# Tile table held in SyncE's registers, empty rows issued before the raw weights, rows in half chunks, one bias DMA

**Profiler page.** One profiled execution on the slowest core, in us unless ns is written; L12 is line 12 of the kernel. 1 busy time (PEld: TensorE's weight loads), 2 busy tenths in 40 slices (PEclk: granted clock), 3 DMA queues, 4 the chain that ended last, 5 costly groups with the idle time before them and its releaser, 6 DMA issues.

```text
span 270.0 us, 5319 instructions
## 1 busy us (share of the span) xinstructions
PE 203.1 (75%) x1744; PEld 168.1 (62%) x1744; DVE 169.9 (63%) x520; ACT 119.6 (44%) x250; POOL 144.7 (54%) x150
## 2 busy tenths in 40 slices
PE   0389999999999894719856657739997987696152
PEld 0336969998999894515753513339896976595021
DVE  2879774551396418246888976507898778487044
ACT  2463083306001704013787552337786876485000
POOL 2069999599997300000377777401666456455440
PEclk9999999999999999785865587958999999999755
DMA  5800041350020000830011114164875764761283
GB/s 160 328 7 0 2 137 41 93 220 1 2 78 0 4 0 1 285 98 0 10 60 50 51 50 138 43 211 147 280 246 188 265 225 161 259 220 63 77 310 120
DMA packets 21498, 31.25 MB, mean 116 GB/s; under 512 B 3680, under 2 KB 11112, under 8 KB 21344
## 3 DMA queue, kind: packets, MB, share of 16 engines
q1 hardware_dynamic: 18336, 24.12, 26.6%
q0 software_dynamic: 2272, 4.69, 5.4%
q10 hardware_dynamic: 864, 2.10, 2.2%
HBM read 13.92 MB, written 6.73 MB: 77 GB/s over the span
## 4 chain that ended last, share of the span: by engine, by line
SPq 23%; PE 22%; POOL 16%; DMA 14%; DVE 13%; issue 7%; ACT 3%; ACTq 0%; DVEq 0%; POOLq 0%
POOL ar_t L328 14%; PE ps L1064 10%; SPq L405 7%; SPq L375 5%; SPq L403 5%; DMA expert_rows<-bandf 3%; PE ps L1017 3%; DMA bandf<-in_band 3%; DMA ar_qf<-rank_rows 2%; DMA xs<-expert_rows 2%; PE ps L1231 2%; DVE ar_ln L743 1%; PE ps L1091 1%; PE ps L1104 1%; POOL w2p L442 1%
## 5 line engine op out<-in xcount | busy, mean ns | idle before, releaser
L328 POOL TENSOR_TENSOR ar_t<-bandf,pwt 128x640 f32<-128x640 f32 (+1 forms) x56 | 60.3, 1116 | 13.2 <-DVE ar_ln L709 13.2
L471 POOL DMA_INDIRECT rank_rows<-ar_t,xs x39 | 38.4, 985 | 41.8 <-DVE ar_t L989 41.2
L466 POOL DMA_INDIRECT expert_rows<-ar_t,rt x32 | 31.3, 977 | 47.3 <-DVE ar_t L905 38.5
L1064 PEld LDWEIGHTS ps<-ar_x,ar_t 128*128 128x128 f32 x480 | 54.4, 190 | 1.7 <-issue 1.3
L1064 PE MATMUL ps<-ar_x,ar_t 128*128 128x128 f32 (+2 forms) x480 | 55.2, 274 | 0.2 <-POOL ar_t L328 0.2
L1017 PE MATMUL ps<-ar_ln 128*128 128x128 f16 x468 | 34.2, 226 | 0.0
L1282 PE MATMUL ps<-w2p,ar_t 128*128 x156 | 32.2, 273 | 1.1 <-DVE ar_t L989 1.1
L1017 PEld LDWEIGHTS ps<-ar_ln 128*128 128x128 f16 x468 | 29.6, 102 | 0.0
L976 DVE TENSOR_SCALAR ar_t<-ar_t 128x512 f16<-128x512 f32 x39 | 16.7, 429 | 20.2 <-PE ps L1282 9.9
L978 DVE SCALAR_TENSOR_TENSOR ar_t<-ar_t 128x512 f16<-128x512 f32 x39 | 27.0, 692 | 1.3
L733 DVE STREAM_TRANSPOSE ar_ln<-ps 128x512 f32<-128x512 f32 x12 | 8.6, 713 | 29.1 <-PE ps L1064 28.9
(11 more groups left out here) (146 smaller groups left out, 351.3 us busy)
## 6 DMA issues: line engine op xcount, KB each, us to landing
ar_ln<-w1p SPq DMA_DIRECT2D x39, 256.0 KB
xs<-expert_rows SPq DMA_DIRECT2D x39, 65.0 KB, 2.3
wst<-in_w SPq DMA_DIRECT2D x8, 256.0 KB, 3.6
ar_ln<-in_w SPq DMA_DIRECT2D x4, 512.0 KB, 5.9
bandf<-in_band SPq DMA_DIRECT2D x3, 640.0 KB, 8.4
ar_ln<-in_x_tok SPq DMA_DIRECT2D x4, 256.0 KB, 4.3
ar_u<-in_x_ch ACTq DMA_DIRECT2D x1, 1024.0 KB, 4.8
ar_qf<-rank_rows SPq DMA_DIRECT2D x4, 256.0 KB, 4.6
```

The costliest lines, as they stand in the source:

```text
L328: ins = engine.tensor_tensor(out[:, o, g0:g1], band, w.unsqueeze(2).unsqueeze(3).broadcast_to(shape), ALU.mult)
L466: pool.indirect_dma_start(rows_d, bass.IndirectOffsetOnAxis(ap=posu[:, r * NT + t:r * NT + t + 1], axis=0), rr[r][:, t, :], None).then_inc ...
L471: pool.indirect_dma_start(back_d, bass.IndirectOffsetOnAxis(ap=xs[t % XS][:, C + 1:C + 2].bitcast(U32), axis=0), yy[u], None).then_inc(s_y ...
L1064: ins = mm_(out[:, :, y0:y1], th[h % 2][:, at:at + P], xpv[ty][:, :, g, y0 + dy:y1 + dy], start=dy == 2, stop=dy == 1)
```

**Old kernel.**

| | us |
|---|---|
| median of 3 runs | 274.86 (272.81 to 275.14) |
| the profiled execution | 271.82 |
| its span | 270.0 |
| busy: TensorE matmul / VectorE / ScalarE / GpSimd | 203.1 / 169.9 / 119.6 / 144.7 |

**Computes.**

```python
# x: (8, 128, 16, 16) f32; 2048 tokens of 128 channels, 8 experts, top 2, hidden width 512
x = x + conv_block(layernorm_over_channels(x))   # qkv, 5x5 depthwise, pointwise, linear attention, projection, batch norm
t = tokens(x)
n = layernorm(t)
probs = softmax(n @ W_g)
top_w, top_idx = top_k(probs, 2)
h = gelu(n @ w1[e] + b1[e])                      # for the two experts e of each token
t = t + sum_k top_w[k] * (h @ w2[e] + b2[e])
```

**Change tried.** The two tables of expert and row become one, `btab` = row * 8 + expert. SyncE reads it in two loads of 19 and 20 values into registers that it holds, and unpacks each tile's number by a divide and a remainder. The first DMA of empty rows stands before the raw-weight loads instead of behind them. Row 0 of `w1p` takes all biases by one DMA. Rows are made in halves of a chunk on ScalarE and VectorE, with a scatter of the first copies able to start after the first half; `residual(c + 1)` stands behind both halves. The three operations that split the biases move from before `norm1(0)` to after the last chunk. ScalarE does a small Gelu ahead of the tiles.

```diff
--- before.py
+++ after.py
@@ -167,7 +167,7 @@
         kvt = sb("kvt", NT * (C + VW))
         kvv = kvt[:].rearrange("p (t c) -> p t c", c=C + VW)
         rt = sb("rt", 512)
-        etab, rtab, ptab = sb("etab", TAB, I32), sb("rtab", TAB, I32), sb("ptab", E, I32)
+        etab, btab, ptab = sb("etab", TAB, I32), sb("btab", TAB, I32), sb("ptab", E, I32)
 
 
         ar_ln = Arena("ar_ln", 2 * NTOK)
@@ -294,6 +294,10 @@
 
         WPIECES = E * FB * C // WST
 
+        def half_rows(n):
+
+            return hg[n // 2 % 2].rearrange("p (n t c) -> p n t c", n=2, c=C)[:, n % 2]
+
         def over_tiles(engine, step):
 
             for t in range(TILES):
@@ -355,12 +359,12 @@
                     sp.wait_ge(s_wl, n - 1)
                 sp.dma_start(wst[n % 2][:], w2_d[:, n * WST:(n + 1) * WST]).then_inc(s_wst[n % 2], 16)
 
+            sp.wait_ge(s_padrow, 1)
+            sp.dma_start(rows_d[DUMMY:DUMMY + SPARE * P, :].rearrange("(e p) c -> p e c", p=P), padv[:, 0:SPARE]).then_inc(s_fill, 16)
+
             sp.wait_ge(s_q1, CH)
             for i in range(E // 2):
                 sp.dma_start(ar_ln.t[:, 2 * i * F:2 * (i + 1) * F], w1_d[:, 2 * i * F:2 * (i + 1) * F]).then_inc(s_w1s[i], 16)
-
-            sp.wait_ge(s_padrow, 1)
-            sp.dma_start(rows_d[DUMMY:DUMMY + SPARE * P, :].rearrange("(e p) c -> p e c", p=P), padv[:, 0:SPARE]).then_inc(s_fill, 16)
 
             sp.wait_ge(s_padrow, 2)
             sp.wait_ge(s_tab, 1)
@@ -370,44 +374,40 @@
                 sp.dma_start(rows_d[bass.ds(ends[e], P), :], padv[:, e]).then_inc(s_fill, 16)
             held = []
 
-            def load_tables(t):
-
-                held[:] = zip(*(nc.values_load_multi_w_load_instructions(
-                    tab[0:1, t:t + U] if isinstance(t, int) else tab[0:1, bass.ds(t, U)], engines=[mybir.EngineType.SP], min_val=0, max_val=top,
-                    skip_runtime_bounds_check_because="the tables hold experts and rows of tiles only")[1]
-                    for tab, top in ((etab, E - 1), (rtab, DUMMY + (SPARE - 1) * P))))
-
-
-            load_tables(0)
-            for e in range(E):
-                sp.wait_ge(s_w1h, e + 1)
-                sp.wait_ge(s_w1l, e + 1)
-                if e == 0:
-                    sp.wait_ge(s_sel, 1)
-                sp.dma_start(w1p[0:1, e * 2 * F:(e + 1) * 2 * F], bhl[e:e + 1, :]).then_inc(s_w1b, 16)
-            sp.wait_ge(s_w1b, 16 * E)
-            for u in range(XB):
-                sp.dma_start(w1t[u], w1p[:, bass.ds(held[u][0] * (2 * F), 2 * F)]).then_inc(s_w1t[u], 16)
+            def load_tiles(t0, t1):
+
+                held.extend(nc.values_load_multi_w_load_instructions(
+                    btab[0:1, t0:t1], engines=[mybir.EngineType.SP], min_val=0, max_val=E * (DUMMY + (SPARE - 1) * P) + E - 1,
+                    skip_runtime_bounds_check_because="the table holds experts and rows of tiles only")[1])
+
+            def load_rows(t):
+                if t >= XS:
+                    sp.wait_ge(s_ysc[t % U], 16 * (t // U - 1))
+                sp.dma_start(xs[t % XS], rows_d[bass.ds(held[t] // E, P), :]).then_inc(s_xl[t % XS], 16)
+
+            def load_weights(t):
+                if t >= U:
+                    sp.wait_ge(s_L1, t - U + 1)
+                sp.dma_start(w1t[t % U], w1p[:, bass.ds(held[t] % E * (2 * F), 2 * F)]).then_inc(s_w1t[t % U], 16)
+
+            load_tiles(0, TILES // 2)
+            sp.wait_ge(s_w1h, E)
+            sp.wait_ge(s_w1l, E)
+            sp.wait_ge(s_sel, 1)
+            sp.dma_start(w1p[0:1, :].rearrange("o (e c) -> o e c", e=E), bhl[0:E, :]).then_inc(s_w1b, 16)
+            load_tiles(TILES // 2, TILES)
+            sp.wait_ge(s_w1b, 16)
+            for t in range(XB):
+                load_weights(t)
             sp.wait_ge(s_fill, 16 * (E + 1))
             sp.wait_ge(s_sc, 16 * K * NT)
-            for u in range(U):
-                sp.dma_start(xs[u], rows_d[bass.ds(held[u][1], P), :]).then_inc(s_xl[u], 16)
-            for u in range(XB, U):
-                sp.dma_start(w1t[u], w1p[:, bass.ds(held[u][0] * (2 * F), 2 * F)]).then_inc(s_w1t[u], 16)
-
-            def load(t, u):
-                expert, row = held[u]
-
-                if t >= XS:
-                    sp.wait_ge(s_ysc[u], 16 * (t // U - 1))
-                sp.dma_start(xs[t % XS], rows_d[bass.ds(row, P), :]).then_inc(s_xl[t % XS], 16)
-                sp.wait_ge(s_L1, t - U + 1)
-                sp.dma_start(w1t[u], w1p[:, bass.ds(expert * (2 * F), 2 * F)]).then_inc(s_w1t[u], 16)
-
+            for t in range(U):
+                load_rows(t)
+            for t in range(XB, U):
+                load_weights(t)
             for t in range(U, TILES):
-                if t % U == 0:
-                    load_tables(t)
-                load(t, t % U)
+                load_rows(t)
+                load_weights(t)
 
             load_results(sp, 0)
             for c in range(CH):
@@ -462,7 +462,9 @@
                 pool.wait_ge(s_gate, c + 1)
                 for r, t in [(r, t) for r in range(K) for t in range(c * CT, (c + 1) * CT)]:
                     if t % CT == 0:
-                        pool.wait_ge(s_row1 if r else s_row0, c + 1)
+                        pool.wait_ge(s_row1, c + 1) if r else pool.wait_ge(s_row0, 2 * c + 1)
+                    elif t % CT == CT // 2 and not r:
+                        pool.wait_ge(s_row0, 2 * c + 2)
                     pool.indirect_dma_start(rows_d, bass.IndirectOffsetOnAxis(ap=posu[:, r * NT + t:r * NT + t + 1], axis=0),
                                             rr[r][:, t, :], None).then_inc(s_sc, 16)
 
@@ -592,16 +594,17 @@
                     ins = nc.scalar.activation(gexv[:, t % CT], gdv[:, t % CT], ACT.Exp, scale=smv[:, 4, t:t + 1])
                 ins.then_inc(s_ge, 1)
                 if c >= 2:
-                    act.wait_ge(s_row0, c - 1)
-                for t in range(c * CT, (c + 1) * CT):
-                    a = slice(t % CT * C, (t % CT + 1) * C)
-                    ins = nc.scalar.activation(hg[c % 2][:, a], ps[6 + c % 2][:, a], ACT.Identity, bias=smv[:, 3, t:t + 1], scale=smv[:, 4, t:t + 1])
-                ins.then_inc(s_xr, 1)
-
-                act.wait_ge(s_xr, c + 1)
-                if c == 0:
-                    act.wait_ge(s_start, 1)
-                copy(rh[0][:, c * CT:(c + 1) * CT, 1:C], hg[c % 2].rearrange("p (t c) -> p t c", c=C)[:, :, 1:C], S).then_inc(s_rhi, 1)
+                    act.wait_ge(s_row0, 2 * (c - 1))
+                for n in (2 * c, 2 * c + 1):
+                    for t in range(n * CT // 2, (n + 1) * CT // 2):
+                        a = slice(t % CT * C, (t % CT + 1) * C)
+                        ins = nc.scalar.activation(hg[c % 2][:, a], ps[6 + c % 2][:, a], ACT.Identity, bias=smv[:, 3, t:t + 1], scale=smv[:, 4, t:t + 1])
+                    ins.then_inc(s_xr, 1)
+
+                    act.wait_ge(s_xr, n + 1)
+                    if n == 0:
+                        act.wait_ge(s_start, 1)
+                    copy(rh[0][:, n * CT // 2:(n + 1) * CT // 2, 1:C], half_rows(n)[:, :, 1:C], S).then_inc(s_rhi, 1)
 
             for c in range(2):
                 q1_out(c)
@@ -623,6 +626,8 @@
             for c in range(CH):
                 act.wait_ge(s_gt, c + 1)
                 copy(gT[0:E, c * CN:(c + 1) * CN], ps[4 + c][0:E, :]).then_inc(s_gtc, 1)
+
+            copy(ypart[0][:, 0:1], const("iota")[:, 0:1], UN, ACT.Gelu)
 
             def x_copy(t):
                 act.wait_ge(s_fT, t + 1)
@@ -900,37 +905,38 @@
 
             def row_parts(c):
 
-                dve.wait_ge(s_rhi, c + 1)
+                for n in (2 * c, 2 * c + 1):
+                    dve.wait_ge(s_rhi, n + 1)
+                    t = slice(n * CT // 2, (n + 1) * CT // 2)
+                    v.scalar_tensor_tensor(rh[0][:, t, C + 1:2 * C], half_rows(n)[:, :, 1:C], S, rh[0][:, t, 1:C], ALU.mult, ALU.subtract).then_inc(s_row0, 1)
+                if c + 1 < CH:
+                    residual(c + 1)
+                dve.wait_ge(s_row0, 2 * c + 2)
                 t = slice(c * CT, (c + 1) * CT)
-                v.scalar_tensor_tensor(rh[0][:, t, C + 1:2 * C], hg[c % 2].rearrange("p (t c) -> p t c", c=C)[:, :, 1:C], S, rh[0][:, t, 1:C],
-                                       ALU.mult, ALU.subtract).then_inc(s_row0, 1)
-                dve.wait_ge(s_row0, c + 1)
                 v.tensor_copy(rr[1][:, t, 0:C].bitcast(U32), rr[0][:, t, 0:C].bitcast(U32)).then_inc(s_row1, 1)
+
+            norm1(0)
+
+            dve.wait_ge(s_fill, 16)
+            v.tensor_copy(padv[:, :, C + 1].bitcast(U32), const("pad")[:, 0:E].bitcast(U32)).then_inc(s_padrow, 1)
+            norm1(1)
+            norm1(2)
+            residual(0)
+            for c in range(CH):
+                statistics(c)
+                choose(c)
+                scales(c)
+                positions(c)
+                gates(c)
+                row_parts(c)
+                if c == 0:
+                    norm1(3)
 
```

(28 more changed lines are left out.)

**Effect.** Change in run time: -5.7%.

| | before | after |
|---|---|---|
| median, us | 273.96 (4 runs, 272.81 to 275.14) | 258.34 (4 runs, 257.69 to 259.12) |
| ratio, 95% interval | | 0.9431 (0.9373 to 0.9488) |
| the profiled execution / its span | 271.82 / 270.0 | 258.47 / 256.7 |
| TensorE / VectorE / ScalarE / GpSimd busy | 203.1 / 169.9 / 119.6 / 144.7 | 199.0 / 170.9 / 119.3 / 145.4 |

The kernel is faster by 15.6 us by the medians. The engines do nearly the same work (TensorE is busy for 4.1 us less, the other three for at most 1.0 us more or less): most of the time came out of idle stretches.

The account below looks back on a forecast made before the run. VectorE's wait for empty rows, SyncE's eight bias DMAs and SyncE feeding the tile stage were taken to bind. Terms 6.5 + 3 + 1 + 5 = 15.5 us, 15 kept: 260 us, range 255 to 266.

Parts of the forecast that it names:

- the one for the single bias DMA: Before the tile stage, SyncE: one DMA replaces eight, saves some 4 us, register loads may take 1 back: 3 us.
- the one for the early Gelu: Before the first Gelu: its 1.28 us table load moves into ScalarE's idle time, saving 1 us.
- the one for the chunks: Around 110 us: VectorE's wait for empty rows goes, nearly 9 us, less the later residual: 6.5 us net.
- the one for the tile stage: Tile stage: without SyncE's table loads all tiles run near 1.55 us, over about 34 tiles: 5 us.
- The residual behind both halves: Start of the next chunk's chain: waiting for ScalarE's second half makes it some 1 to 2 us later in two chunks.
- The three operations that split the biases, forecast to cancel: VectorE: the bias operations leave the place around 110 us but come back ahead of the tables, so they cancel.
- The unpacking of row and expert: SyncE's tile feeding: a divide and a remainder add a few register steps, absorbed.
- strongest case for a slower kernel: Residual costs 3 us every chunk, empty rows land late, SyncE above 1.8 us a tile: 279 us; slower by over 1% 0.03.

**Why the forecast of 260 us held, and which of its steps did not.**

The prediction named 260 us, 255 to 266, and 258.34 was measured. The direction was right, and so were the places of the two large gains. Of the four terms, the one for the single bias DMA had no gain behind it, the one for the early Gelu shows none, the one for the chunks came out 1 us too high and the one for the tile stage too low. The total is closer than its parts.

**Main cause.** Two waits went away: VectorE's for the first empty rows to land, and TensorE's, in the tile stage, for a SyncE held up by reading tables into registers. The first, 9.0 us, was on the path whole: with those rows issued behind the raw weights again, the kernel takes 268.16 us, 10.4 more by the ratios to the kernel before (0.981 against 0.9431). And the loads of expert and row, read six tiles at a time inside the tile stage, did hold TensorE up: with them put back the kernel takes 266.66 us, 8.2 more by the ratios, and the stage from TensorE's first tile to the last sum is 71.6 us instead of 63.3. Against both stands the residual of the next chunk, which the change moves behind both halves of the rows: with it ahead of them again the kernel takes 253.79 us, 4.5 less.

**Chunks and empty rows, forecast 6.5 us net.** The forecast was that VectorE's wait of nearly 9 us goes, less what the next chunk's residual costs behind both halves of the rows. The mechanism is right. The first statistics come 10.6 us earlier, 9.0 from the wait and the rest from the bias operations that left this place. The residual behind both halves, forecast at 1 to 2 us in two chunks and taken at 2.5, costs 3.8 us over the four (34.4 to 38.2): 1.4 and 1.5 us in the second and third, as forecast, where ScalarE's Exp, scaling and high parts came into the chain, and some 0.5 and 0.3 us in the first and last, which the forecast left out. With the residual ahead again the chunks take 34.4 us. The three operations that split the biases, forecast to cancel, do: they won about 1.5 us in one place and cost 1.4 in the other. Up to the last weight split the net is 5.4 us.

**One bias DMA, forecast 3 us.** This is the step that failed: "saves some 4 us, of which the second half of the register loads may take 1 back" (SyncE reads the tile table in two loads, of 19 and 20 values). It took the start of the tile stage to wait for SyncE's DMAs alone, and sized SyncE's second register load too low. The one DMA takes 0.85 us to issue against 5.14 for eight, as foreseen. But the second register load took 4.7 us, not about what the first took (1.8), and stood where the DMAs had been. The first weights of a tile came 4.6 us earlier than before, when the weights themselves were split 5.4 us earlier: 0.8 us lost ("from 169 to 177 us", as the forecast had it, is also too long: the eight DMAs were issued by 173.9 us, and the first weights at 175.2). The Trainium skill's page "DMA: Bandwidth & Descriptors", section "Latency and other measured facts", gives a floor of some 600 ns for a `tensor_load`. The traces agree: the loads of six values took 0.72 to 2.07 us, and the 20 values 4.7 us, all above that floor.

Even a short load on SyncE would have won next to nothing, as another bound stood in the same place: TensorE reads the tiles' experts into its own registers, 5.7 us for the second half. In the kernel before, that load ran from 173.5 to 179.2 us, and the first tile matmul began at 179.4. In the changed one it ended at 173.9 and the first tile began at 174.8. With the tables read in sixes again, SyncE has no second load there, and its first weights go out 3.3 us after the last split of them starts, against 5.8 in the kernel before: so the one bias DMA does save SyncE 2.5 us. But TensorE's first tile starts 10.0 us after that split in both. The whole cost of SyncE's second load is the 0.8 us by which the changed kernel's 10.8 us lie above this.

**Early Gelu, 1 us, and table loads out of the tile stage, 5 us.** Forecast 6 together, measured 8.4. The mechanism, that SyncE fed the tiles too slowly because of its table loads, is right; without them SyncE takes 1.30 us a tile, as forecast. The size was low since the tile rate was: forecast about 1.55 us a tile, measured 1.43. The window of the kernel before with 1.53 still had two of SyncE's loads in it, at 193.98 and 194.86 us, and was taken as nearly TensorE's own pace. The profiled run of the change was rather a long one in this stage: with the empty rows issued behind the raw weights, with the residual ahead of both halves and with both register loads ahead of the wait for the weights the stage took 61.2, 61.5 and 61.0 us, so that 8.4 is the least of what the traces give and 10.7 the most; 1.2 to 1.4 us of its length lie ahead of the first sum of a tile (8.5 us from TensorE's first tile, 7.1 to 7.3 in the other three). The table loads account for it, as the stage returned to 71.6 us with only them put back and the early Gelu kept. The early Gelu was not measured by itself. The load of 1.28 us did leave its place between the first copies and the first Gelu, but with the table loads put back the stage takes 71.6 us with the early Gelu and took 71.7 without, so nothing of the 1 us forecast for it shows there. The unpacking of row and expert is absorbed, as forecast: SyncE's register steps ahead of a weight DMA take 0.09 us where they took 0.05.

**The sum.** The trace's 5.4 - 0.8 + 8.4 is 13.0 of 13.3 us; the forecast terms made 15.5. An overrated start (3 forecast, -0.8 measured) and an underrated tile stage met in a total that came out near. The median difference, 15.6 us, agrees with 15.5 only by that and by the profiled run of before having been a quick one.

**The other side.** The prediction's strongest case for a slower kernel, 279 us, supposed three things. The residual's cost was real, but 3.8 us in all and not 3 in each chunk; the empty rows did not land late; SyncE, feared above 1.8 us a tile, took 1.30, under TensorE's 1.43.

**What to carry to other kernels.**

A DMA that an in-order engine waits for, when only its place behind larger transfers makes it late, can be worth its whole wait once moved ahead; read the wait's length in the trace and check that the buffer is ready earlier. Before moving an operation behind another engine's work, look at what starts the next round: here one 0.67 us operation took 3.8 us out of the gain, and putting it first made the kernel 253.79 us instead of 258.34. Reading tables into registers in the inner stage cost 8.2 us here, and reading them ahead costs some at the start; look at every engine that reads them, and not only at the one that is changed. Before counting a gain on one engine, look in the trace for a second one that becomes ready at the same moment: here 2.5 us saved on SyncE moved nothing, as TensorE was not ready either.

**What the runs showed of the hardware that was not expected.**

- The duration of a register load is far from even. On SyncE 19 values took 1.77 us, and the 20 after them 4.70 (4.08 with no bias DMA beside them). On TensorE's sequencer the same two counts took 2.0 to 2.1 and 5.6 to 5.9 us in all six traces, and the first tile began 0.1 to 1.0 us after the second of them ended. The second of two successive loads of this length was the slow one each time, wherever it stood and on either engine. Neither the bias DMA beside it nor the padding and the scatters, which are over by then in the changed kernel, explain it. No run tells why.
- 455 KB of empty rows land 4.8 us after their issue in the changed kernel, with nothing issued on SyncE's queue for 18 us before them, and 9.4 us after it in the kernel before, right behind four loads of 512 KB.
- From 186 to 215 us of the changed kernel TensorE was busy for 29.00 of 29 us at a granted clock of 1.00, and VectorE for 27.51 of them. That is 1.43 and 1.35 us a tile, nearly even: by this estimate a faster TensorE would soon meet VectorE.
